# Two graph layers over a sparse adjacency: VectorE's steps written out with single waits, left gathers moved, rows weighed by ScalarE

### Which function is being tuned?

```python
# x (8192, 128) f32; adj (8192, 8192) int32, an entry is 1 with probability 0.000488 (4 in a row)
h = relu(layernorm(x))
hw = h @ W                                        # layer 0: graph attention
e = (hw @ a[:128])[:, None] + (hw @ a[128:])[None, :]
e = where(e > 0, e, 0.01 * e)
x = x + elu(softmax(where(adj > 0, e, -1e12), axis=1) @ hw)

f = relu(layernorm(x))                            # layer 1: cosine attention
Qn, Kn = cos_normalize(f @ Wq.T), cos_normalize(f @ Wk.T)
att = softmax(where(adj > 0, Kn @ Qn.T, -9e15), axis=1)
p = att @ f                                       # a row without neighbours keeps f
out = x + 0.5 * p + 0.5 * f
```

### What was edited?

VectorE's stream and drain steps are straight code instead of a loop over pairs of steps. Where a step had about ten points at which VectorE waited for all of its earlier marked instructions, each instruction now waits for the one result that it reads, and the instructions of the nine tiles are interleaved anew. 30 tiles of left gathers stand in the stream, in steps 42 to 63 and ahead of the GpSimd operation `invs`, and 14 tiles in the drain (1, 1, 1, 1, 3, 4, 5, 5 gathers in its steps, 7 behind it); before, 20 and 20. For the room, several tiles now share memory. In layer 1 ScalarE multiplies the gathered rows by the weights, and VectorE writes the plain 0/1 matrix with one comparison.

```diff
-EARLY = 20
-AHEAD = 20
+EARLY = 30
+AHEAD = 14
+IN_DRAIN = (1, 1, 1, 1, 3, 4, 5, 5)
...
     def mark(self, instruction):
         self.count = self.count + 1
         self.links += 1
         instruction.then_inc(self.done, 1)
+        return self.count
 
     def need(self, count):
 
-        if not isinstance(count, int) or count:
+        if isinstance(count, int) and count > self.waited:
+            self.waited = count
+            self.engine.wait_ge(self.done, count)
+        elif not isinstance(count, int):
             self.engine.wait_ge(self.done, count)
...
-        spread = sb("spread", [P, 2, EDGES])
+        spread = away
...
# GpSimd
+                if isinstance(s, int) and first <= s < T:
+                    done = LEFT * EARLY * (s - first) // (T - first)
+                    gather_left(done, LEFT * EARLY * (s - first + 1) // (T - first))
                 if due(s, 8):
                     after(pool, norms_kept, s - 8 + 1)
                     nc.gpsimd.tensor_tensor(invs[:, par], n2s[:, par], minus_half[:, 0:2],
                                             ALU.pow).then_inc(inv_ready, 1)
-            first = T - EARLY
...
             for s in range(T, T + LAGS):
                 step(s, s % 2)
-                upto = EARLY + AHEAD * (s - T + 1) // LAGS
-                for t in range(done, upto):
-                    gather_left(t, t % 4)
-                done = upto
+                gather_left(done, done + IN_DRAIN[s - T])
+                done = done + IN_DRAIN[s - T]
+            gather_left(done, LEFT * (EARLY + AHEAD))
...
# ScalarE, layer 1
                     if due(s, 0):
-                        after(act, b_spread, s - 2 + 1)
+                        after(act, b_u, s - 2 + 1)
                         measure(s, par, b_away)
                     if due(s, 2):
                         after(act, b_dot, s - 2 + 1)
                         nc.scalar.activation(weight[:, par], logit[:, par], ACT.Exp).then_inc(b_weight, 1)
+                        after(act, b_weight, s - 2 + 1)
+                        after(act, b_sum, s - 4 + 1)
+                        for c in range(CHUNKS):
+                            last = nc.scalar.activation(GW[:, par, c, 0:D + 2],
+                                                        edges_of(s - 2, (ph - 2) % DEEP, c)[:, 0:D + 2], ACT.Copy,
+                                                        scale=weight[:, par, c:c + 1])
+                        last.then_inc(b_scaled, 1)
...
# VectorE, stream and drain (two of the places)
-                chain.settle()
-                if due(s, 7):
-                    mark(nc.vector.bn_aggr(mv1[:], st1[:]))
-                if due(s, 5):
-                    mark(nc.vector.tensor_tensor(lg[:], lz[:], edge_src[:, odd, :, 1], ALU.subtract))
...
+                if lag(7):
+                    chain.need(st_at)
+                    mv_at = mark(nc.vector.bn_aggr(mv1[:], st1[:]))
...
+                if lag(5):
+                    chain.need(lz_at)
+                    lg_at = mark(nc.vector.tensor_tensor(lg[:], lz[:], edge_src[:, odd, :, 1], ALU.subtract))
...
-            steps(dve, LAGS, step, 2, chain, MARKS)
+            for s in range(T + LAGS):
+                step(s, s % 2)
...
# VectorE, layer 1
                     if due(s, 3):
-                        after(dve, b_weight, s - 3 + 1)
-                        weigh(s - 3, odd, range(CHUNKS), b_collect)
+                        after(dve, b_sum, s - 5 + 1)
+                        nc.vector.tensor_tensor(
+                            collect[:, odd], lane[:].unsqueeze(1).broadcast_to([P, CHUNKS, P]),
+                            edge_row[:, s - 3, :].unsqueeze(2).broadcast_to([P, CHUNKS, P]), ALU.is_equal) \
+                            .then_inc(b_collect, 1)
```

More of the change, by code:

```diff
@@ L60, in __init__ @@
         self.engine, self.done, self.count, self.links = engine, done, 0, 0
+        self.waited = 0
     def link(self, instruction):
@@ L131, in build @@
         nmr = sb("nmr", [P, 2, GROUP])
-        h0 = sb("h0", [P, 2, GROUP, D])
-        stage = sb("stage", [P, 2, GROUP, ROW])
+        h0 = room[:, 15 * D:(15 + 2 * GROUP) * D].rearrange("p (a k d) -> p a k d", a=2, k=GROUP)
+        stage = room[:, 23 * D:23 * D + 2 * GROUP * ROW].rearrange("p (a k r) -> p a k r", a=2, k=GROUP)
+        row_out = sb("row_out", [P, 2, ROW])
         dst = sb("dst", [P, T])
@@ L201, in build @@
         flag = sb("flag", [P, 1], I32)
-        unread = h0[:].rearrange("p a k d -> p (a k) d")
+        unread = sb("unread", [P, 2, D])
         n2s = sb("n2s", [P, 2, 2])
@@ L206, in build @@
         kn_t = away[:, 0, 2 * D:3 * D]
-        qn_b = spread[:, 0, 0:CB]
+        qn_b = room[:, 0:CB]
         p_b = collect[:, 0, 0:4].rearrange("p c q -> p (c q)")
@@ L309, in build @@
         b_collect = sem("b_collect")
+        b_scaled = sem("b_scaled")
         b_sum = sem("b_sum")
@@ L365, in general_sync @@
         def general_sync(sp):
+            for k in range(4):
+                sp.wait_ge(l_gathered[k], 16 * LEFT * (EARLY + AHEAD) // 4)
             sp.wait_ge(g_dTc, 1)
@@ L671, in build @@
                    for c in range(CHUNKS)] for p in range(2)]
+        GW = room[:, T * LEFT * ROW + 12 * ROW:T * LEFT * ROW + 12 * ROW + 2 * CHUNKS * ROW] \
+            .rearrange("p (a c r) -> p a c r", a=2, c=CHUNKS)
+        product = room[:, T * LEFT * ROW + 24 * ROW:T * LEFT * ROW + 24 * ROW + CHUNKS * D] \
+            .rearrange("p (c d) -> p c d", c=CHUNKS)
         GR = room[:, T * LEFT * ROW:(T * LEFT + DEEP * (CHUNKS - LEFT)) * ROW] \
@@ L750, in _ @@
             nc.gpsimd.memset(stage[:], 1.0).then_inc(consts, 1)
-            pool.wait_ge(consts, 4)
+            nc.gpsimd.memset(row_out[:], 1.0).then_inc(consts, 1)
+            pool.wait_ge(consts, 5)
             nc.gpsimd.affine_select(out=ident[:], in_=ident[:], compare_op=ALU.not_equal, fill=1.0,
@@ L796, in gather, with gather_left @@
                     in_offset=bass.IndirectOffsetOnAxis(ap=nodes, axis=0)).then_inc(landed, 16)
-            def gather_left(t, ph):
-                after(pool, l_gathered[ph], (t - ph) * (16 * LEFT // 4))
-                for c in range(LEFT):
+            def gather_left(first, last):
+                for k in range(first, last):
+                    t, c, ph = k // LEFT, k % LEFT, k // LEFT % 4
+                    if c == 0:
+                        after(pool, l_gathered[ph], (t - ph) * (16 * LEFT // 4))
                     gather(GL[:, t, c], rows1[0:N // SIDES + 1, :], edge_node[:, t, c:c + 1], l_gathered[ph])
+            first = 42
             def step(s, par):
@@ L833, in _ @@
                 pool.wait_ge(stored1[par], 16 * T // 4)
-            def step_early(s, ph):
-                step(s, (ph + first) % 2)
-                gather_left(s - first, ph)
             for s in range(first, T):
-                step_early(s, (s - first) % 4)
+                step(s, s % 2)
+            done = LEFT * EARLY
             pool.wait_ge(bits_ready, 2 * T)
             pool.wait_ge(halves_added, 2 * T)
-            done = EARLY
             for s in range(T, T + LAGS):
                 step(s, s % 2)
-                upto = EARLY + AHEAD * (s - T + 1) // LAGS
-                for t in range(done, upto):
-                    gather_left(t, t % 4)
-                done = upto
+                gather_left(done, done + IN_DRAIN[s - T])
+                done = done + IN_DRAIN[s - T]
+            gather_left(done, LEFT * (EARLY + AHEAD))
             for par in range(2):
@@ L900, in _ @@
             norm_relu(1, 1)
-            act.wait_ge(consts, 5)
+            act.wait_ge(consts, 6)
             both(2, 0)
@@ L944, in step @@
                     after(act, mid_ready, s - 2 + 1)
-                    after(act, spread_ready, s - 4 + 1)
+                    after(act, spread_out, s - 4 + 1)
                     measure(s - 2, par, away_ready)
@@ L979, in _ @@
             pe.wait_ge(w_loaded, 80)
-            pe.wait_ge(consts, 5)
+            pe.wait_ge(consts, 6)
             nc.tensor.transpose(bank[4][:, 0:D], w0x[:, 0:D], ident[:])
@@ L1105, in step_b @@
                         after(pe, b_collect, s - 3 + 1)
+                        after(pe, b_scaled, s - 3 + 1)
                         after(pe, b_out, s - 5 + 1)
@@ L1132, in keep_sources @@
                     .then_inc(sources_kept, 1)
-            dve.wait_ge(consts, 5)
+            dve.wait_ge(consts, 6)
             for k in range(BITS):
@@ L1233, in mark_rows, with weigh @@
                 last.then_inc(ready, 1)
-            def weigh(t, par, chunks, ready):
+            def weigh(t, par, chunks):
                 for c in chunks:
@@ L1238, in weigh, with lag @@
                                                    weight[:, par, c:c + 1], ALU.is_equal, ALU.mult)
-                last.then_inc(ready, 1)
-            MARKS = 29
+                return last
             def step(s, par):
                 odd = 1 - par
```

(175 more changed lines are left out.)

52 lines of the change are left out of this document (11 added, 41 removed).

### What does the profiler show before the change?

One profiled execution on the slowest core, in us unless ns is written; L12 is line 12 of the kernel. 1 busy time (PEld: TensorE's weight loads), 2 busy tenths in 40 slices (PEclk: granted clock), 3 DMA queues, 4 the chain that ended last, 5 costly groups with the idle time before them and its releaser, 6 DMA issues.

```text
span 1255.2 us, 25203 instructions
## 1 busy us (share of the span) xinstructions
PE 860.5 (69%) x4120; PEld 582.2 (46%) x4120; DVE 938.3 (75%) x5837; ACT 759.1 (60%) x1249; POOL 748.7 (60%) x819
## 2 busy tenths in 40 slices
PE   3756777777877777768776777776235666677776
PEld 2533444444444444444444444444125566666665
DVE  6766778888888787878887878876334555599998
ACT  4768877888888787878787778873121111133331
POOL 4533445545454545454666566667777777777775
PEclk9777877878787778777778787876557767699998
DMA  7979999999999999999999999962222323333332
GB/s 237 328 249 365 419 394 391 364 387 365 372 378 361 357 369 358 372 379 364 377 370 376 360 370 383 384 256 48 54 51 59 65 64 65 63 71 71 70 72 58
DMA packets 68669, 329.39 MB, mean 262 GB/s; under 512 B 14994, under 2 KB 39956, under 8 KB 52244
## 3 DMA queue, kind: packets, MB, share of 16 engines
q1 hardware_dynamic: 48148, 285.69, 58.2%
q0 software_dynamic: 20480, 43.29, 15.0%
HBM read 316.08 MB, written 12.85 MB: 262 GB/s over the span
## 4 chain that ended last, share of the span: by engine, by line
POOL 31%; DMA 23%; issue 17%; DVE 16%; PE 10%; DVEq 2%; ACT 1%; POOLq 0%; SPq 0%; ACTq 0%
DMA G<-rows,gather_at 19%; POOL room L794 19%; POOL G L794 9%; PE bank L1018 4%; POOL rs L817 2%; DVE top L1181 2%; DMA rows<-stage 2%; DVE collect L1237 2%; DVE at L1184 1%; DMA room<-rows,edge_node 1%; PE bank L1073 1%; PE bank L1065 1%; PE bank L1108 1%; POOL invs L826 1%; PE bank L1101 1%
## 5 line engine op out<-in xcount | busy, mean ns | idle before, releaser
L910 ACT ACTIVATE summed_half<-room 128x4096 uint8<-128x4096 int32 x128 | 461.8, 3608 | 6.8 <-DVE edge_mid L1226 3.9
L794 POOL DMA_INDIRECT G<-rows,gather_at x320 | 310.0, 969 | 157.2 <-issue 84.7
L794 POOL DMA_INDIRECT room<-rows,edge_node x320 | 309.9, 968 | 94.1 <-issue 90.6
L1018 PE MATMUL bank<-room,planes 128*128 128x512 fp8e5 x1024 | 336.8, 485 | 0.0
L1018 PEld LDWEIGHTS bank<-room,planes 128*128 128x128 fp8e5 x1024 | 121.5, 119 | 196.4 <-issue 140.0
L1237 DVE TENSOR_SCALAR collect<-lane,edge_row,weight 128x128 f32<-128x128 f32 x640 | 177.1, 350 | 2.6 <-ACT weight L974 0.4
L892 ACT ACTIVATE away<-edge_mid,neg_mid 128x320 f32<-128x320 f32 x256 | 129.4, 553 | 81.7 <-DVE neg_mid L1332 74.5
L1101 PE MATMUL bank<-H,spread 128*128 (+1 forms) x640 | 108.4, 328 | 99.8 <-DVE spread L1230 99.8
L826 POOL TENSOR_TENSOR invs<-n2s,minus_half 128x2 f32<-128x2 f32 x64 | 52.4, 818 | 172.0 <-DVE n2s L1371 171.9
L974 ACT ACTIVATE weight<-logit 128x5 f32<-128x5 f32 x64 | 13.3, 208 | 230.3 <-DVE logit L1463 230.3
L1061 PE MATMUL bank<-count,tri 128*128 (+1 forms) x128 | 33.5, 332 | 169.5 <-DVE count L1310 169.5
(11 more groups left out here) (154 smaller groups left out, 1315.3 us busy)
## 6 DMA issues: line engine op xcount, KB each, us to landing
room<-in_adj SPq DMA_DIRECT2D x128, 2048.0 KB
G<-rows,gather_at POOLq DMA_INDIRECT x320
room<-rows,edge_node POOLq DMA_INDIRECT x320, 2.7
rows<-stage SPq DMA_DIRECT2D x16, 264.0 KB, 4.1
rows<-stage SPq DMA_DIRECT2D x64, 66.0 KB
out_rows<-hp SPq DMA_DIRECT2D x64, 64.0 KB
w0x<-in_w SPq DMA_DIRECT2D x1, 64.0 KB, 1.9
room<-in_wq SPq DMA_DIRECT2D x1, 64.0 KB, 2.1
```

What stands on the lines that cost most here:

```text
L794: nc.gpsimd.indirect_dma_start(out=rows, out_offset=None, in_=table, in_offset=bass.IndirectOffsetOnAxis(ap=nodes, axis=0)).then_inc(lande ...
L910: nc.scalar.activation(summed_half[:], wide[:, par, h * HALF:(h + 1) * HALF], ACT.Copy, accum_out=entries[:, t, h:h + 1]).then_inc(halves_ ...
L1018: last = nc.tensor.matmul(words[par], planes[:, k], low_byte[:, par, k * WORDS:(k + 1) * WORDS], start=(k == 0), stop=(k == BITS - 1))
```

### How fast was the old version?

| | |
|---|---|
| measured, three runs | 1254.49, 1256.75, 1259.25 us; median 1256.75 |
| the profiled execution | 1256.95 us, span 1255.2 us |
| busy | TensorE 69%, weight loads 46%, VectorE 75%, ScalarE 60%, GpSimd 60% |
| moved | 329.39 MB, mean 262 GB/s |
| chain that ended last | GpSimd 31%, DMA 23%, issue 17%, VectorE 16%, TensorE 10% |

### Did it help?

The kernel now needs 3.0% less time.

The changed kernel takes 1221.02 us (median of 1216.62 to 1224.30), the kernel before 1258.0 us beside it: a ratio of 0.9704, with a 95% interval of 0.9661 to 0.9746. The prediction was 1219 us, 1192 to 1242. The profiled execution has a span of 1220.0 us.

The account below looks back on a forecast made before the run. After the stream GpSimd's row of gathers was taken as the bound; in the stream nobody plainly, with busy DMA engines capping the gain. 1257 - 25 (gathers) - 13 (stream) = 1219 us, 1192 to 1242 in 8 of 10 cases.

Parts of the forecast that it names:

- GpSimd's row of gathers binds everything behind the stream, 1.25 us a gather; 20 fewer bring 25 us.: Drain and second layer: gathers follow each other every 1.25 us on the path to the end; moving them gives minus 25 us.
- 15 us of it in the drain, 10 us in the second layer.: Behind the stream: 12 gathers leave the drain (15 us) and 8 leave the second layer (10 us).
- ScalarE's weighing brings little, as GpSimd needs 3.75 us a tile.: Second layer: five scalings on mostly idle ScalarE cost nothing and bring little; GpSimd still needs 3.75 us a tile.
- The stream gains 13 us.: Stream: removing VectorE's full waits and TensorE's waits for its count, with 20 more gathers placed there, counts minus 13 us.
- a bound of 25: Stream: a quicker VectorE brings at most the early load rate in all tiles, about 5% of some 500 us, 25 us.
- In the stream nobody is plainly the limit, and DMA engines that are 0.96 to 0.98 busy cap the gain.: Stream: TensorE waits 2.5 us a tile for VectorE, VectorE idles a fifth; busy DMA engines limit the gain to 25 us.
- The rival: straight code fetched through full DMA engines, 1 us a step, 1296 us.: Stream: fetching VectorE's straight code and crowding gathers cost 1 us in each of 64 steps, about 1296 us; chance slower 0.08.

### Why was the prediction right in the sum, and where its parts were off?

The measured 37 us have two causes in two parts of the kernel. The left gathers (two of a tile's five in the second layer, which can be made before the stream of adjacency loads is over) that were moved into the stream shorten what comes after it by 23.0 us: from the last adjacency matmul to the last gather it took 392.2 us before and 369.2 after. VectorE's steps with single waits shorten the stream, less what the extra gathers there take back: 851.4 us before, 839.0 after. With both undone and all else kept, the kernel took 1258.4 us, as before (ratio 1.0008, 0.9994 to 1.0023); the moved gathers alone brought it to 1238.2 us, the new steps alone to 1241.4, and 20.3 and 17.0 us add up to the whole.

- *GpSimd's row of gathers binds everything behind the stream, 1.25 us a gather; 20 fewer bring 25 us.* Held, with 23.0 us for 25; in this part GpSimd waited 8.2 us for other engines, beyond the 0.30 us between two gathers, and 4.9 us before the change. With the left gathers alone put back the kernel took 1241.4 us and this part 396.5 us, though VectorE's new steps were kept; with VectorE's old steps alone put back this part stayed at 371.7 us.
- *15 us of it in the drain, 10 us in the second layer.* This step missed as to place. With the flag at the end of the drain, which opens the second layer, as the border, the drain lost 21.9 us and the second layer to its last gather 1.1 us. Seven of the drain's 28 left gathers stand behind its last step. GpSimd was still at them when the other engines had the flag at 902.6 us, and read the flag only at 907.2 us (below). Seven gathers are 8.8 us that the drain gave to the second layer: 15 and 8.8 are 23.8, 10 less 8.8 is 1.2. The sum is what one row of 1.25 us each makes it, wherever the border lies.

```profile
L870 POOLq TENSOR_LOAD <-flag x1: 496/496/496, 907.2 to 907.2; - x1
```

- *ScalarE's weighing brings little, as GpSimd needs 3.75 us a tile.* Held: with the weighing back on VectorE the kernel took 1225.9 us, not told apart from 1221.0 by the intervals (ratios to the kernel before of 0.9692 to 0.9782 and 0.9661 to 0.9746), and the part behind the stream took 367.1 us, against 369.2 with it on ScalarE.
- *The stream gains 13 us.* The total held, 12.4 us, in part by luck: 13 was chosen under a bound of 25 and not worked out, and 12.4 is what is left of a larger gain. With the old place of the gathers the new steps ended the stream at 832.1 us instead of 850.9, 18.8 us earlier, and with the 20 extra gathers it ended 6.9 us later. An estimate for these: GpSimd's DMA queue took 15.8% of the DMA engines' 1220 us for 640 gathers, 0.30 us each, so 6 us for 20. With the old steps the same gathers cost nothing to be seen, 848.9 us beside 850.9. That they cost time only where the DMA engines are full fits this, but is not shown: in two kernels that differ only in the second layer the stream ended 3.7 us apart.
- *In the stream nobody is plainly the limit, and DMA engines that are 0.96 to 0.98 busy cap the gain.* Only half right. With a quarter less to load in 54 tiles, the stream of the kernel before ended only 25.5 us earlier, that of the changed kernel 78.6 us earlier. Before, VectorE's steps set most of the pace; after, the loads do. Whether they do so by filling the DMA engines or by holding up the store of a row tile behind them was not separated, and with the smaller loads the granted clock rose too, from 0.79 to 0.88 between 300 and 500 us.
- *The rival: straight code fetched through full DMA engines, 1 us a step, 1296 us.* It did not come. The queue for instructions moved 57 packets (0.47 MB) instead of 33 (0.27 MB), still 0.1% of the DMA engines' time, and the stream got shorter.

What the new steps removed: from 300 to 500 us VectorE of the kernel before waited for its own results in four places (total us, times, longest), 13.1 us in 55 waits, a third of the 39.6 us that it was idle. The changed kernel has no such wait there.

```profile
DVE edge_src L1363 <- DVE rest L1192: 4.0, 16, 0.2
DVE count L1310 <- DVE top L1181: 3.7, 16, 0.2
DVE count L1294 <- DVE used L1288: 3.5, 15, 0.2
DVE node L1355 <- DVE word_at L1351: 1.9, 8, 0.2
```

In all VectorE was idle for longer after the change, 51.5 us of these 200, as its busy time fell from 160.40 to 148.47 us with somewhat more instructions. One of the four places in the timeline of the kernel before, at 611 us (start, length, instruction, [idle before]):

```profile
611.52 0.16 DVE L1285 TENSOR_SCALAR logit<-lg 128x5 f32<-128x5 f32 x1
611.59 0.18 DVE L1288 TENSOR_TENSOR used<-row_info,side_from 128x32 f32<-128x32 f32 x1
612.00 0.19 DVE L1294 TENSOR_REDUCE count<-used 128x32 f32 x1 [0.23 <-DVE used L1288]
```

Two instructions that don't depend on each other start 0.07 us apart; the one that needs the result of its neighbour starts 0.23 us after that one's end. In the changed kernel three others stand between the same pair (`used` and the first `count`), and the wait for `used` is gone; the 0.86 us idle there is a wait for TensorE:

```profile
406.18 0.18 DVE L1318 TENSOR_TENSOR used<-row_info,side_from 128x32 f32<-128x32 f32 x1
406.28 0.16 DVE L1323 TENSOR_SCALAR logit<-lg 128x5 f32<-128x5 f32 x1
407.31 0.29 DVE L1327 COPY h2T<-bank 128x128 f32<-128x128 f32 x1 [0.86 <-PE bank L1081]
407.52 0.16 DVE L1330 TENSOR_TENSOR first_by<-bank,side 128x10 f32<-128x10 f32 x1
407.59 0.18 DVE L1334 TENSOR_REDUCE count<-used 128x2 f32<-128x32 f32 x1
```

The Trainium skill, page "VectorE: DVE Perf Modes", section "The DRAIN you can't avoid", says that a read right behind the write on VectorE needs a semaphore or an instruction in between, or a strict ordering mode, and that eight copies with a semaphore after each took no longer than with one at the end. No run here took such a wait away. As to its price this trace differs: 0.23 us idle where the wait stands right behind, none where other work lies in between; the measurement decides.

### What carries over to other kernels?

Where one engine issues work at a fixed price and hardly ever waits for another, count its items behind each stage's end and forget the borders of the stages: 20 gathers at 1.25 us forecast 25 us, and 23 came. A part that only relieves engines beside that row, as the weighing moved to ScalarE, brings nothing until the row itself is shorter. A busy share near 1 of the DMA engines doesn't say that they set the pace: cut the bytes and see how much the stage shortens.

### What did the runs show of the hardware that was not expected?

DMA engines 0.96 to 0.98 busy were not the main limit: with 57 MB of 268 MB of the adjacency not read, the share fell to 0.77 from 300 to 500 us and the stream of the kernel before shortened by 25.5 of 851.4 us. At 375 GB/s, a rate of that stream, 57 MB would be 152 us (an estimate). At 0.99 to 1.00, after the change, the same cut took 78.6 us.

In the changed kernel ScalarE waits 36.1 us in 16 steps, from 300 to 500 us, for a store of 66 KB. It is issued right behind 4 MB of loads on the same queue, and takes as long as they do (DMA issues: kind and count, KB each, median us from issue to landing):

```profile
room<-in_adj SPq DMA_DIRECT2D x128, 2048.0 KB, 13.6
...
rows<-row_out SPq DMA_DIRECT2D x64, 66.0 KB, 13.2
```

The Trainium skill, page "DMA: Bandwidth & Descriptors", section "Queues, rings and completion order", says that on each DMA engine the descriptors of a queue are consumed in order; these 13.2 us beside 13.6 agree. This store is also 48.7% of the chain that ended last from 100 to 820 us, 2.1% in the kernel before. Whether a store on another queue would shorten the stream was not tried.

VectorE's new comparison in the second layer can hold up a gather. One comparison takes 0.81 us, and a gather that started 0.14 to 0.20 us after one took 1.43 to 1.49 us instead of 0.94: three in the changed kernel, ten with the left gathers put back, seven with VectorE's old steps put back. With the weighing back on VectorE, in five shorter instructions, no gather of the second layer took over 1.25 us. In the changed kernel (start, length):

```profile
1023.03 0.81 DVE L1480 TENSOR_TENSOR collect<-lane,edge_row 128x640 f32<-128x640 f32 x1
1023.17 1.48 POOL L809 DMA_INDIRECT room<-rows,edge_node  x1 [0.30 <-issue]
```

That is 0.5 us for each of the three, and what the two engines contend for is not shown.
